# Attention's first loads placed inside the projection, and its weight loads spread over the chunks

### Which function is being tuned?

```python
q_hk  = (layernorm(x) @ Wq.T).reshape(B, S, H, K)
q_big = rope(einsum('bshk,hkq->bshq', q_hk, w_kc_q))
kv_r  = rope(ctx_512)                                   # 375 x 128 for each of 32
scores = einsum('bhsr,bhlr->bhsl', q_big @ W_qr, kv_r @ W_kr)
attn  = softmax(scores)
ctx_c = einsum('bhsl,bld->bhsd', attn, kv_r)
x = x + tanh(g0) * ((ctx_c @ w_kc_kv.T) reshaped @ Wo.T)
h = new_gelu(bitlinear(layernorm(x), w1))               # activations to 8 bits, weights ternary
x = x + tanh(g1) * bitlinear(h, w2)
```

### What does the change do?

The buffer that holds rows and then ternary weights in the projection now lives on, and the rotation tables, the raw keys, their scratch and five query chunks lie in it. At unit 100 of the projection SyncE loads the tables, the first keys and three query chunks; at unit 110 GpSimd turns the first keys. In attention the output weights are issued one quarter at each of chunks 1 to 4, the feed-forward weights at chunks 12, 14 and 16. The order of the first copies is changed too.

```diff
+EARLY_LOAD, EARLY_TURN = 100, 110
...
+        early["stay"] = sb("rows_then_weights_then_keys", [P, 2 * GB * DM])
...
+def key_views(stay):
+
+    cos_k, sin_k, raw, tmp = (stay[0:LP, i * DQ:(i + 1) * DQ].rearrange("p (j d) -> p j d", j=LJ) for i in range(4))
+    chunks = stay[:, 4 * DQ:4 * DQ + QS * CW].rearrange("p (q u s) -> p q u s", q=QS, u=CH)
+    return cos_k, sin_k, raw, tmp, chunks
...
+def key_sines(pool, early, b):
+    cos_k, sin_k, raw, tmp, _ = key_views(early["stay"])
+    half = DC // 2
+    pool.wait_ge(early["kv_got"], b * 16 + 16)
+    pool.tensor_tensor(tmp[:, :, 0:half], raw[:, :, half:DC], sin_k[:, :, 0:half], ALU.mult)
+    pool.tensor_tensor(tmp[:, :, half:DC], raw[:, :, 0:half], sin_k[:, :, half:DC], ALU.mult).then_inc(early["kv_step"], 1)
+
+
+def key_cosines(pool, early, b):
+    cos_k, sin_k, raw, tmp, _ = key_views(early["stay"])
+    pool.wait_ge(early["kv_step"], b * 3 + 1)
+    pool.tensor_tensor(raw, raw, cos_k, ALU.mult).then_inc(early["kv_step"], 1)
+    pool.wait_ge(early["kv_step"], b * 3 + 2)
+    pool.tensor_tensor(raw, raw, tmp, ALU.add).then_inc(early["kv_step"], 1)
...
+            if u == EARLY_LOAD:
+                sp.wait_ge(w_tern, 4 * JOBS)
+                sp.wait_ge(spare_filled, use_number("w", JOBS - 1, 1) + 1)
+                sp.wait_ge(stage_kept[0], 16 * JOBS)
+                cos_k, sin_k, raw, tmp, chunks = key_views(shared)
+                sp.dma_start(cos_k, t["cos_k"][:, :, :]).then_inc(early["tables_got"], 16)
+                sp.dma_start(sin_k, t["sin_k"][:, :, :]).then_inc(early["tables_got"], 16)
+                sp.dma_start(raw, key_rows(t, 0)).then_inc(early["kv_got"], 16)
+                for n in range(3):
+                    last = units.index((CH * n + CH - 1, 0)) // 2
+                    sp.wait_ge(kept[0], 16 * (last + 1))
+                    sp.wait_ge(kept[1], 16 * (last + 1))
+                    sp.dma_start(chunks[:, n, :, :], query_rows(t, n)).then_inc(early["q_got"][n], 16)
...
+            if u == EARLY_TURN:
+                pool.wait_ge(early["tables_got"], 32)
+                key_sines(nc.gpsimd, early, 0)
+                key_cosines(nc.gpsimd, early, 0)
...
-        load_kv(0)
-        for tab, name in ((cos_k, "cos_k"), (sin_k, "sin_k")):
-            sp.dma_start(tab[:, :, :], t[name][:, :, :]).then_inc(fixed_in, 16)
-        load_q(0)
-        load_q(1)
-        load_kv(1)
-        load_q(2)
         load_q(3)
         load_res(0)
         load_res(1)
-        sp.dma_start(w["w1T"][:, :, :], t["w1T"][:, :, :]).then_inc(w_got, 16)
-        sp.dma_start(w["w2T"][:, :, :], t["w2T"][:, :, :]).then_inc(w_got, 16)
...
+        load_kv(1)
         for n in range(NCH + 6):
             b, c = at(n)
             if n + 4 < NCH:
                 load_q(n + 4)
+            if n == 12:
+                sp.dma_start(w["w1T"][:, :, :], t["w1T"][:, :, :]).then_inc(w_got, 16)
+            if n == 14:
+                sp.dma_start(w["w2T"][:, :, :], t["w2T"][:, :, :]).then_inc(w_got, 16)
+            if n == 16:
...
-        pool.wait_ge(fixed_in, 32)
-        sines(0)
-        cosines(0)
-        for c in range(CPB):
-            pool.dma_start(w["Wvo"][:, c * CH:(c + 1) * CH, :, :],
-                           t["wvo"][c * CH:(c + 1) * CH].rearrange("h p k d -> p h k d")).then_inc(wvo_got[c], 16)
+        q_rest(0)
         kv_rest(0)
-        q_rest(0)
         for n in range(NCH):
+            if 1 <= n <= CPB:
+                c = n - 1
+                pool.dma_start(w["Wvo"][:, c * CH:(c + 1) * CH, :, :],
+                               t["wvo"][c * CH:(c + 1) * CH].rearrange("h p k d -> p h k d")).then_inc(wvo_got[c], 16)
...
+        q_lead(0)
+        kvT_lead(0)
         kv_lead(0)
-        kvT_lead(0)
-        q_lead(0)
```

More of the change, by code:

```diff
@@ L87, in program @@
         bank = ctx.enter_context(nc.psum_tensor("bank", [P, 8, BANK], F32))
+        early = {name: ctx.enter_context(nc.semaphore(name)) for name in ("tables_got", "kv_got", "kv_step")}
+        early["q_got"] = [ctx.enter_context(nc.semaphore(f"q_got{i}")) for i in range(QS)]
+        early["stay"] = sb("rows_then_weights_then_keys", [P, 2 * GB * DM])
         with ExitStack() as s:
-            project(nc, t, s, ident, gate_x, bank)
+            project(nc, t, early, s, ident, gate_x, bank)
         w = {
@@ L98, in program, with query_rows, key_rows, project @@
             w["Wvo"] = s.enter_context(nc.sbuf_tensor("Wvo", [P, H, 2, DM], F32R))
-            attend(nc, t, w, s, ident, gate_x, bank)
+            attend(nc, t, w, early, s, ident, gate_x, bank)
         with ExitStack() as s:
             ffn(nc, t, w, s, ident, bank)
-def project(nc, t, s, ident, gate_x, bank):
+def key_views(stay):
+    cos_k, sin_k, raw, tmp = (stay[0:LP, i * DQ:(i + 1) * DQ].rearrange("p (j d) -> p j d", j=LJ) for i in range(4))
+    chunks = stay[:, 4 * DQ:4 * DQ + QS * CW].rearrange("p (q u s) -> p q u s", q=QS, u=CH)
+    return cos_k, sin_k, raw, tmp, chunks
+def query_rows(t, n):
+    b, c = n // CPB, n % CPB
+    g, k = b // GB, b % GB
+    return t["absorbed"][g * H + c * CH:g * H + (c + 1) * CH, :, k * S:(k + 1) * S].rearrange("h p c -> p h c")
+def key_rows(t, b):
+    return t["ctx_512"][b].rearrange("(p j) d -> p j d", j=LJ)
+def key_sines(pool, early, b):
[10 more added lines that the diff above has]
+    pool.tensor_tensor(raw, raw, tmp, ALU.add).then_inc(early["kv_step"], 1)
+def project(nc, t, early, s, ident, gate_x, bank):
     def sb(name, shape, dt=F32):
@@ L133, in project @@
     ident_b = sb("ident_b", [P, P], BF16)
-    shared = sb("rows_then_weights", [P, 2 * GB * DM])
+    shared = early["stay"]
     rows = shared[0:S, :].rearrange("p (q b d) -> p q b d", q=2, b=GB)
@@ L724, in _, with attend @@
                 invert(u // 2 + 2)
-def attend(nc, t, w, s, ident, gate_x, bank):
+def attend(nc, t, w, early, s, ident, gate_x, bank):
     def sb(name, shape, dt=F32):
@@ L734, in sem @@
         return s.enter_context(nc.semaphore(name))
-    cos_k, sin_k = sb("cos_k_sb", [LP, LJ, DC]), sb("sin_k_sb", [LP, LJ, DC])
-    QC = sb("QC", [P, QS, CH, S])
+    cos_k, sin_k, kv_raw, kv_tmp, QC = key_views(early["stay"])
     q_parts = sb("q_parts", [P, 2, 2, CH, S], F32R)
-    kv_raw = sb("kv_raw", [LP, LJ, DC])
-    kv_tmp = sb("kv_tmp", [LP, LJ, DC])
     kv_parts = sb("kv_parts", [LP, 2, 2, LJ, DC], F32R)
@@ L750, in attend @@
     halves = sb("halves", [P, 6])
-    fixed_in, w_got, zeroed = sem("fixed_in2"), sem("ffn_weights_got"), sem("zeroed")
+    w_got, zeroed = sem("ffn_weights_got"), sem("zeroed")
     wvo_got = [sem(f"wvo_got{c}") for c in range(CPB)]
-    q_got = [sem(f"q_got{i}") for i in range(QS)]
+    q_got, kv_got, kv_step = early["q_got"], early["kv_got"], early["kv_step"]
     q_high, q_ready = sem("q_part_high"), sem("q_part_ready")
-    kv_got, kv_step, kv_high, kv_ready = sem("kv_got"), sem("kv_step"), sem("kv_high"), sem("kv_ready")
+    kv_high, kv_ready = sem("kv_high"), sem("kv_ready")
     kv_turned, kvT_high, kvT_ready = sem("kv_turned"), sem("kvT_high"), sem("kvT_ready")
@@ L835, in load_q @@
         def load_q(n):
-            b, c = at(n)
             if n >= QS:
                 sp.wait_ge(q_ready, n - QS + 1)
-            g, k = b // GB, b % GB
-            sp.dma_start(QC[:, n % QS, :, :], t["absorbed"][g * H + c * CH:g * H + (c + 1) * CH, :, k * S:(k + 1) * S].rearrange(
-                "h p c -> p h c")).then_inc(q_got[n % QS], 16)
+            sp.dma_start(QC[:, n % QS, :, :], query_rows(t, n)).then_inc(q_got[n % QS], 16)
         def load_kv(b):
[L844 to L847, removed]
+            sp.wait_ge(kv_ready, b)
+            sp.wait_ge(kv_turned, b)
+            sp.dma_start(kv_raw[:, :, :], key_rows(t, b)).then_inc(kv_got, 16)
         def load_res(n):
@@ L867, in _ @@
         load_res(1)
-        sp.dma_start(w["w1T"][:, :, :], t["w1T"][:, :, :]).then_inc(w_got, 16)
-        sp.dma_start(w["w2T"][:, :, :], t["w2T"][:, :, :]).then_inc(w_got, 16)
-        sp.dma_start(w["w1s"][:, :], t["w1s"].rearrange("(a n) -> a n", a=1).to_broadcast((P, HID))).then_inc(w_got, 16)
-        sp.dma_start(w["w2s"][:, :], t["w2s"].rearrange("(a n) -> a n", a=1).to_broadcast((P, DM))).then_inc(w_got, 16)
+        load_kv(1)
         for n in range(NCH + 6):
@@ L875, in _ @@
                 load_q(n + 4)
+            if n == 12:
[3 more added lines that the diff above has]
+            if n == 16:
+                sp.dma_start(w["w1s"][:, :], t["w1s"].rearrange("(a n) -> a n", a=1).to_broadcast((P, HID))).then_inc(w_got, 16)
+                sp.dma_start(w["w2s"][:, :], t["w2s"].rearrange("(a n) -> a n", a=1).to_broadcast((P, DM))).then_inc(w_got, 16)
             if c == 3 and b + 2 < B:
@@ L888, in _ @@
     def _(pool):
[L889 to L899, removed]
         def kv_rest(b):
@@ L930, in _ @@
             if n % CPB == 0 and prepared(n):
-                sines(prepared(n))
+                key_sines(nc.gpsimd, early, prepared(n))
```

(2 more changed lines are left out.)

### Where does the old version spend its time?

One profiled execution on the slowest core, in us unless ns is written; L12 is line 12 of the kernel. 1 busy time (PEld: TensorE's weight loads), 2 busy tenths in 40 slices (PEclk: granted clock), 3 DMA queues, 4 the chain that ended last, 5 costly groups with the idle time before them and its releaser, 6 DMA issues. The chain is left out here.

```text
span 2214.8 us, 34686 instructions
## 1 busy us (share of the span) xinstructions
PE 2085.3 (94%) x11091; PEld 1633.8 (74%) x11120; DVE 1580.3 (71%) x3435; ACT 1127.9 (51%) x2623; POOL 1682.6 (76%) x1400
## 2 busy tenths in 40 slices
PE   5779999999999999579999999999999999969998
PEld 4556677676767677369998899899998999945554
DVE  6778888777777777356666676666766676659886
ACT  3333233233222222256666666666666666649996
POOL 2337777777765565578889888898889888839998
PEclk8899999999999999789999999999999999989999
DMA  4112332333211211551111121212211112011221
GB/s 126 54 34 102 110 105 94 97 89 102 75 67 61 85 59 43 175 195 43 51 51 51 48 56 47 60 39 61 51 51 47 53 51 56 24 53 48 68 64 47
DMA packets 146181, 154.68 MB, mean 70 GB/s; under 512 B 85562, under 2 KB 116820, under 8 KB 145108
## 3 DMA queue, kind: packets, MB, share of 16 engines
q1 hardware_dynamic: 143892, 144.09, 21.5%
q0 software_dynamic: 2112, 8.39, 1.1%
HBM read 95.81 MB, written 56.63 MB: 69 GB/s over the span
## 5 line engine op out<-in xcount | busy, mean ns | idle before, releaser
L913 POOL TENSOR_SCALAR probs<-probs,r_sum 112x375 f32<-112x375 f32 x512 | 629.1, 1237 | 113.7 <-DVE r_sum L1097 113.5
L398 POOL TENSOR_TENSOR rope<-rope,rope_sin 128x448 f32<-128x448 f32 x384 | 449.0, 1184 | 338.5 <-DVE rope_sin L670 273.6
L1091 DVE TENSOR_REDUCE neg_max<-bank 112x1 f32<-112x375 f32 x512 | 278.2, 543 | 162.1 <-PE bank L961 160.1
L1050 ACT CAST pT<-bank 125x336 fp32r<-125x336 f32 x512 | 225.2, 440 | 238.6 <-PE bank L969 238.2
L1102 DVE TENSOR_TENSOR pT<-bank,pT 125x336 fp32r<-125x336 f32 x512 | 256.1, 500 | 100.8 <-ACT pT L1050 96.5
L1042 ACT ACTIVATE probs<-bank,neg_max 112x375 f32<-112x375 f32 x512 | 297.2, 581 | 45.1 <-DVE neg_max L1091 30.8
L667 DVE TENSOR_TENSOR rope<-bank,cos_q_sb 128x448 f32<-128x448 f32 x384 | 237.2, 618 | 66.0 <-PE bank L406 65.6
L969 PE MATMUL bank<-ident,probs 112*125 112x112 f32 x1536 | 248.0, 270 | 2.5 <-DVE pT L1102 1.5
L969 PEld LDWEIGHTS bank<-ident,probs 112*125 112x125 f32 x1536 | 241.9, 190 | 5.1 <-POOL probs L913 4.2
L542 ACT CAST q_high<-bank 128x448 fp32r<-128x448 f32 x128 | 68.0, 531 | 312.6 <-PE bank L406 312.6
L404 PE MATMUL bank<-xT,WqT 128*128 128x448 f32 x512 | 200.8, 392 | 14.7 <-DVE xT L613 10.4
(11 more groups left out here) (135 smaller groups left out, 4703.7 us busy)
## 6 DMA issues: line engine op xcount, KB each, us to landing
absorbed_scratch<-absorbed SPq DMA_DIRECT2D x128, 224.0 KB, 2.1
QC<-absorbed_scratch SPq DMA_DIRECT2D x128, 224.0 KB, 2.7
rows_then_weights<-in_L_ffn_w SPq DMA_DIRECT2D x8, 1024.0 KB, 5.5
wvo_scratch<-wvo_parts SPq DMA_DIRECT2D x16, 512.0 KB, 2.9
Wvo<-wvo_scratch POOLq DMA_DIRECT2D x4, 2048.0 KB, 18.1
rows_then_weights<-in_x SPq DMA_DIRECT2D x32, 224.0 KB, 2.6
x_rows<-in_x SPq DMA_DIRECT2D x28, 256.0 KB, 4.6
x_scratch<-x_rows SPq DMA_DIRECT2D x28, 256.0 KB, 2.1
```

The lines of the kernel that those rows point to most:

```text
L398: nc.gpsimd.tensor_tensor(rope[:, v % RS, j, :], rope[:, v % RS, j, :], rope_sin[:, j, :], ALU.add).then_inc(summed, 1)
L913: nc.gpsimd.tensor_scalar(probs[:, m % PR, :], probs[:, m % PR, :], r_sum[:, 1, m % CH:m % CH + 1], None, ALU.mult).then_inc(scaled, 1)
L1050: nc.scalar.copy(pT[:, n % 2, 0, :, u, :], probs_out(m)).then_inc(p_high, 1)
L1091: nc.vector.tensor_reduce(neg_max[:, m % CH:m % CH + 1], score_in(m), AX.X, ALU.max, negate=True).then_inc(maxed, 1)
```

### How fast was the old version?

| | |
|---|---|
| median of 3 runs | 2211.32 us (2208.03 to 2216.3) |
| the profiled execution, its time | 2216.61 us |
| the profiled execution, its span | 2214.8 us |
| TensorE busy | 2085.3 us (94%) |
| GpSimd busy | 1682.6 us (76%) |
| VectorE busy | 1580.3 us (71%) |
| ScalarE busy | 1127.9 us (51%) |
| last matmul of the projection, start | 905.26 us |
| first score of attention, start | 926.26 us |

### What happened to the run time?

The edit saved 1.0% of the run time.

The changed kernel takes 2189.62 us (median of 4 runs, 2187.55 to 2193.51) against 2212.99 us before (4 runs, 2208.03 to 2216.3): the ratio is 0.9898, 95% interval 0.9874 to 0.9923, or 23.4 us less.

What follows compares the result with a forecast made beforehand. With TensorE busy 99.48 of 100 us from 1000 us, only the seam and attention's first eight steps could gain. 13.9 + 11 - 3, about 22 us, gave 2189 us, range 2180 to 2200.

Steps and rivals of the forecast that it cites:

- The seam: Between projection and attention: first score about 2.4 us after 909.97, near 912.4, so 13.9 us gained.
- The starved chunks: Attention's first eight steps: of ScalarE's 6.08 and 8.01 us waits for query chunks, about 11 of 14.1 us come back.
- the issuing of the output weights: In GpSimd's first attention steps: 3.24 us of issuing lands there, a cost counted within 3 us for both costs.
- The cost in the projection: In the projection: early turning, 3.2 us of GpSimd work, holds it for perhaps 1 us.
- that term: Projection and GpSimd's first attention steps: early turning and output-weight issuing together cost 3 us beyond what slack hides.
- The way to the other side: Attention's loads and the projection: new waits exceed the seam's gain, ending near 2217 us; chance of slower 0.02.
- the two terms of the ramp: About 11 us back from starved query chunks, less 3 us for output-weight issuing and early turning.

### Why was the prediction right?

The main cause: attention's first score no longer waits for loads and turning at the block's opening, and three query chunks are in store when the weights crowd the DMA engines. With this part alone (the weights issued at once, as before) the kernel took 2192.73 us, 21.2 us less than the kernel before run beside it (2213.96) and nearly all of the 23.4; with the spread weights alone it took 2201.70 us, 12.3 less. With both parts put back it took 2208.72 us, 19.1 us more than the changed kernel; the 4.5 us by which this is still under the kernel before run beside it (2213.17) belong to neither part, and their cause is open.

- **The seam, from the last unit of the projection to attention's first score: 13.9 us foretold, 14.2 measured.** The sum took the wait from the block's opening to the tables, the turning, and the issue of the output weights off the path, and left 2.4 us of copies; 2.13 us were left. With the turning alone put back to the block's opening the first score came 3.40 us later behind it; with loads and turning both put back, but the weights spread, the seam was 11.5 us longer than in the changed kernel. The new order of the first copies has a share of its own: with both parts put back the first score came 4.39 us behind the turning of the keys instead of 5.34.
- **The starved chunks: 11 us back, less the issuing of the output weights, foretold; 8.9 us measured in the ramp, from the first score to the first exponent of chunk 9.** The size was right, the cause only in part. The prediction put these waits down to the weights. They are: spread weights alone bring the ramp from 81.8 to 72.3 us. But the early chunks alone, with the weights still at once, bring it to 77.9, as chunks in store need not queue. And the prediction left out the order of issue: the first chunk that was waited for, chunk 2, had stood behind the second keys in SyncE's queue and was issued only at 925.49, yet 8.0 us ahead of the feed-forward weights (933.49), so it did not queue behind these. With both parts put back, but chunk 2 issued at the block's opening, it was not waited for; the ramp stayed at 81.6 us, while the wait for the second keys grew from 2.2 to 4.8 us. The two gains overlap: the early part is worth 18.1 us alone in seam and ramp (115.6 to 97.5) and 10.9 on top of the other (103.6 to 92.7), the spreading 12.0 alone and 4.7 on top. In time the 3.1 us of the spreading on top (2192.73 against 2189.62) aren't separated by the intervals (0.9893 to 0.9922 and 0.9874 to 0.9923); the trace with the weights at once shows where it lies, in waits of 3.0 us for chunk 4 and 4.6 us for the third keys.
- **The cost in the projection: 1 us foretold, none measured.** The step "the early turning holds the projection for perhaps 1 us" was mis-sized. The timeline of the changed kernel shows GpSimd's four operations in the projection with its sums on either side:

```profile
781.29 1.16 POOL L453 TENSOR_TENSOR rope<-rope,rope_sin 128x448 f32<-128x448 f32 x1 [0.62 <-DVE rope_sin L728]
782.40 0.60 POOL L130 TENSOR_TENSOR s_then_weights_then_keys<-s_then_weights_then_keys 125x192 f32<-125x192 f32 x1
782.96 0.60 POOL L131 TENSOR_TENSOR s_then_weights_then_keys<-s_then_weights_then_keys 125x192 f32<-125x192 f32 x1
783.64 1.00 POOL L137 TENSOR_TENSOR s_then_weights_then_keys<-s_then_weights_then_keys 125x384 f32<-125x384 f32 x1
784.72 1.01 POOL L139 TENSOR_TENSOR s_then_weights_then_keys<-s_then_weights_then_keys 125x384 f32<-125x384 f32 x1
785.69 3.38 POOL L453 TENSOR_TENSOR rope<-rope,rope_sin 128x448 f32<-128x448 f32 x3
```

  GpSimd then does three sums in one go (3.38 us) that it otherwise does with waits between, and the projection lost nothing: from unit 20 to the last unit it took 687.0 us, before 687.1, and with the turning put back to attention's opening the units from 108 on took the same 121.1 us. The other part of that term, the issuing of the output weights in GpSimd's first steps (0.99 and three times 0.82 us in the changed kernel), was not measured apart; it is inside the 8.9 us of the ramp.
- **The way to the other side** (the weights, now one chunk a step, still delay the loads, and the turning blocks the projection) didn't come about: neither ScalarE nor GpSimd waited for a load in the ramp, and the projection lost nothing.

That the total came out within a microsecond (2189 against 2189.62) owes something to chance: the two terms of the ramp together (11 less 3) were 0.9 us short, and the time scatters by 6 us over four runs.

### What carries over to other kernels?

At a seam between two stages look for the first use of each load and whether an engine has slack in the stage before: in the traces 3.2 us of GpSimd's work cost nothing where it waited between operations anyway, and brought the first score forward by their whole length (3.40 us) where the other engines waited for it; in time that was 1.5 us, within the scatter. Two remedies for the same wait (load earlier, or clear the queue ahead of it) don't add up: here 18.1 and 12.0 us alone gave 23 together, all read in the traces. When a crowd of large transfers is moved, follow the delay to the load that stands last behind it, which here was the third keys and not the chunk that had been waited for.

### What did the runs show of the hardware?

While the output weights were on their way on GpSimd's queue (q0), SyncE's queue (q1) moved packet for packet with it in the two stretches that follow. The DMA view of before, from 930 to 939 us (packets and bytes; then queue, kind, packets, MB and the share of time that they took; then an issue and its median time to landing):

```profile
DMA packets 1436, 3.31 MB, mean 367 GB/s; under 512 B 633, under 2 KB 733, under 8 KB 1435
## 3 DMA queue, kind: packets, MB, share of 16 engines
q0 software_dynamic: 718, 2.88, 89.5%
q1 hardware_dynamic: 717, 0.42, 28.6%
```

718 packets against 717, but 2.88 MB against 0.42: the packets of the output weights hold 4 KB each, those of the query chunks mostly 448 B. With the output weights alone put at once it is the same from 918 to 930 us:

```profile
q0 software_dynamic: 1057, 4.20, 92.7%
q1 hardware_dynamic: 1020, 0.44, 20.3%
...
s_then_weights_then_keys<-absorbed_scratch SPq DMA_DIRECT2D x1, 224.0 KB, 12.1
```

By an estimate from these counts a chunk of 512 such packets (224 KB in pieces of 448 B) then gets through in about 6 us (1020 packets in 12 us), and the one issued in that stretch took 12.1 us to land, where the median over the whole changed kernel is 2.8. This fits with three chunks in store riding over 8 MB. With the feed-forward weights alone at once, 5.3 MB ahead in the same queue, GpSimd waited 6.98 us for the third keys; how much of that the quarters of the output weights beside them made was not measured apart. Nor are the counts equal there, from 935 to 945 us:

```profile
q0 software_dynamic: 764, 3.00, 85.5%
q1 hardware_dynamic: 1471, 0.65, 26.8%
```

Why SyncE's queue moved more there stays open. The Trainium skill, "DMA: Bandwidth & Descriptors", section "Queues, rings and completion order", says that each DMA engine takes the queues that it has work for in turn, a packet at a time; the equal counts (718 and 717) agree with equal turns. The same section of the Trainium skill has a packet typically hold 9 to 17 descriptors; the profile lists the pieces of 448 B one by one, so its counts do not show whether a turn takes one piece or several.
